# Second attention layer: max products spread unevenly over the turns, decay exponents made in PSUM ahead of the last step, value bias folded into x

**Profiler page.** How to read it: one execution, slowest core, us unless ns; L and a number is a source line. 1 busy time by engine, 2 the same in 40 slices (tenths; PEclk the granted TensorE clock), 3 DMA queues, 4 the chain that set the end, 5 groups by cost and what they waited for, 6 DMA issues and landing times.

```text
span 1310.8 us, 25420 instructions
## 1 busy us (share of the span) xinstructions
PE 1223.3 (93%) x8927; PEld 632.4 (48%) x8927; DVE 1035.8 (79%) x2258; ACT 853.9 (65%) x1142; POOL 648.1 (49%) x364
## 2 busy tenths in 40 slices
PE   7989799999999999979999869999999999998887
PEld 4656444454454456435666521344444444445543
DVE  3347899999999982269999659788888888875676
ACT  3444367667767766456777264589889889895513
POOL 2236513322390040029999136477777777775600
PEclk9999899999999999999999975699999999998998
DMA  6887696576655501106666778145345354400000
GB/s 203 288 262 236 180 205 149 135 174 170 139 127 111 99 6 67 41 0 194 209 200 199 187 197 166 19 81 99 77 88 95 71 99 86 80 1 25 1 1 17
DMA packets 98926, 156.82 MB, mean 120 GB/s; under 512 B 9552, under 2 KB 56400, under 8 KB 98304
## 3 DMA queue, kind: packets, MB, share of 16 engines
q1 hardware_dynamic: 95600, 147.65, 45.5%
q10 hardware_dynamic: 3216, 7.71, 2.0%
HBM read 112.37 MB, written 42.95 MB: 118 GB/s over the span
## 4 chain that ended last, share of the span: by engine, by line
PE 71%; DVE 9%; issue 7%; ACT 5%; DMA 3%; POOL 2%; SPq 2%; ACTq 0%; POOLq 0%; DVEq 0%
PE PS L623 17%; PE PS L573 16%; PE PS L604 16%; PE PS L322 6%; PE PS L313 5%; DMA v_ones<-Pz 2%; ACT Pz L745 2%; PE PS L1033 2%; DVE Pz L666 2%; PE PS L597 1%; PE PS L452 1%; ACT Pz L743 1%; SPq L300 1%; PE PS L894 1%; DVE Kz L1152 1%
## 5 line engine op out<-in xcount | busy, mean ns | idle before, releaser
L745 ACT ACTIVATE Pz<-PS 128x1024 f32<-128x1024 f32 x488 | 475.7, 1021 | 162.4 <-PE PS L604 156.8
L573 PE MATMUL PS<-Kz,Qz 96*128 96x512 bf16 x1024 | 370.8, 402 | 21.0 <-DMA Qz<-q_parts 10.4
L666 DVE CUSTOM_DVE_ANT_0 Pz<-PS,Tz 128x512 bf16<-128x512 f32 x512 | 334.2, 689 | 50.4 <-PE PS L573 49.0
L763 POOL TENSOR_TENSOR Pz<-Pz 128x1024 int32<-128x1024 int32 x128 | 303.1, 2369 | 130.1 <-ACT Pz L745 129.6
L604 PE MATMUL PS<-Qz,Kz 99*128 99x256 bf16 x2048 | 316.0, 275 | 9.7 <-ACT Pz L743 3.0
L663 DVE TENSOR_REDUCE mx<-PS 128x1 f32<-128x512 f32 x448 | 289.6, 686 | 22.7 <-PE PS L573 22.0
L623 PE MATMUL PS<-Pz,Vz 128*17 128x256 f32 x4096 | 272.8, 384 | 2.6 <-POOL Pz L763 2.4
L604 PEld LDWEIGHTS PS<-Qz,Kz 99*128 99x128 bf16 x2048 | 189.8, 98 | 130.0 <-issue 41.7
L573 PEld LDWEIGHTS PS<-Kz,Qz 96*128 96x128 bf16 x1024 | 99.5, 98 | 182.7 <-DVE mx L666 74.7
L623 PEld LDWEIGHTS PS<-Pz,Vz 128*17 128x17 f32 x4096 | 94.3, 97 | 144.8 <-issue 77.0
L1218 POOL TENSOR_SCALAR Tz<-Pz 128x1024 bf16<-128x1024 int32 x16 | 58.1, 3628 | 151.7 <-DMA Pz<-in_mask_pieces 151.7
(11 more groups left out here) (228 smaller groups left out, 1327.5 us busy)
## 6 DMA issues: line engine op xcount, KB each, us to landing
k_parts<-Pz SPq DMA_DIRECT2D x192, 128.0 KB
Kz<-k_parts SPq DMA_DIRECT2D x64, 384.0 KB, 4.8
Kz<-k_parts SPq DMA_DIRECT2D x64, 256.0 KB, 5.6
Vz<-v_ones SPq DMA_DIRECT2D x56, 272.0 KB, 6.0
v_ones<-Pz SPq DMA_DIRECT2D x16, 544.0 KB, 3.9
Kz<-k_parts SPq DMA_DIRECT2D x64, 128.0 KB, 5.9
Pz<-in_mask_pieces SPq DMA_DIRECT2D x16, 512.0 KB, 7.0
Pz<-in_ctxT SPq DMA_DIRECT2D x16, 512.0 KB, 3.7
```

The lines of the kernel that those rows point to most:

```text
L573: e.matmul(PS[:, unit_bank(L, k, u) if bank is None else bank, :], Qz[0:ROWS, o:o + 128], Kz[b][0:ROWS, hh, c * CH:c * CH + CH], start=Tru ...
L666: e.tensor_tensor_reduce(junk[:, u % 3, :], ps, masks[:, tt, c * CH:c * CH + CH], 1.0, LOWEST, ALU.add, ALU.max, to).then_inc(sem("at_seen ...
L745: m = e.activation(probs(i), PS[:, 2 * (i % 2):2 * (i % 2) + 2, :].rearrange("p a n -> p (a n)"), ACT.Exp)
L763: e.tensor_tensor(to, to, shown[:, i // 2:i // 2 + 1, :].broadcast_to([128, HG, T]), ALU.mult)\
```

**Starting point.**

| what | us |
|---|---|
| time, median of 3 runs (lowest to highest) | 1310.87 (1310.12 to 1314.37) |
| the profiled execution's own time / its span | 1312.64 / 1310.8 |
| busy in the span: TensorE / VectorE / ScalarE / GpSimd | 1223.3 / 1035.8 / 853.9 / 648.1 |
| the same in 1100 to 1120 us, inside the second layer's steps | 19.80 / 17.56 / 17.63 / 15.79 |
| the same in 1180 to 1200 us, early in its last step | 15.59 / 9.91 / 11.63 / 14.09 |

**Computes.**

```python
def _L1_xattn_ref(query, key, value, mask, Wq, bq, Wk, bk, Wv, bv, Wo, bo):
    Q = query @ Wq.T + bq; K = key @ Wk.T + bk; V = value @ Wv.T + bv      # then split in 16 heads of 16
    energy = einsum('bhqd,bhkd->bhqk', Q, K) / sqrt(16)
    energy = where(mask == 0, -1e20, energy)
    attention = softmax(energy, axis=-1)
    x = einsum('bhqk,bhkd->bhqd', attention, V)
    return x.transpose(0, 2, 1, 3).reshape(b, -1, 256) @ Wo.T + bo

def _wkv_scan(time_decay, time_first, k, v):      # in the part after it; k is not used in a step
    def step(carry, kv):
        aa, bb, pp = carry
        ww = time_first + pp;   p = maximum(pp, ww)
        e1 = exp(pp - p);       e2 = exp(ww - p)
        wkv_t = (e1 * aa + e2 * vt) / (e1 * bb + e2 + 1e-06)
        ww2 = time_decay + pp;  p2 = maximum(pp, ww2)
        e1b = exp(pp - p2);     e2b = exp(ww2 - p2)
        return (e1b * aa + e2b * vt, e1b * bb + e2b, p2), wkv_t
```

**Patch.** The table of the second layer's units is replaced: mostly four units a turn, five in every fourth, one in turn 13. In the last step ScalarE lays masks as in the others. The two casts and the spreading copy on VectorE become reductions over one element. The decay exponents are computed in one go, ahead of the normalisation, with PSUM tiles as operands, as min(difference, 0) in place of a maximum and two subtractions, and ScalarE takes their exponentials from tile 8 on instead of tile 20. The value bias, before added to each normalised group, is multiplied by the output weights ahead of the attention and added to the row that x gets.

```diff
 UNITS_AT = (((1, 1, 1),) + ((1, 2, 2), (1, 1, 2)) * 6 + ((1, 0, 1), (1, 1, 2), (0, 0, 1)),
-            ((1, 1, 2),) * 16)
+            ((1, 2, 1), (1, 2, 1), (1, 2, 1), (1, 2, 2)) * 3 + ((1, 2, 1), (0, 0, 1), (1, 1, 2), (1, 1, 2)))
 def masked_by_act(k, i):
-    return i % 2 == 1 and i % 8 != 1 and k < STEPS - 1
+    return i % 2 == 1 and i % 8 != 1
 # at_dve_top
-            e.tensor_copy(mparts[:, 0, :], mneg[:, :]).then_inc(sem("at_top"), 1)
+            e.tensor_reduce(mparts[:, 0, :], mneg[:, :].unsqueeze(2), AX.X, ALU.max).then_inc(sem("at_top"), 1)
...
-            e.tensor_copy(mparts[:, 1, :], mres[:, :]).then_inc(sem("at_top"), 1)
+            e.tensor_reduce(mparts[:, 1, :], mres[:, :].unsqueeze(2), AX.X, ALU.max).then_inc(sem("at_top"), 1)
 # at_act_step
-                if i == NT - 12 and L == 1 and k == STEPS - 1:
+                if i == 8 and L == 1 and k == STEPS - 1:
                     tm_act_decay(e)
 # fin_pe_early
             if j == 1:
+                if L == 1:
+                    e.wait_ge(sem("tm_exponents"), 1)
 # fin_dve_part
-            e.tensor_copy(zwide[:, 0:hi - lo].rearrange("p (a m) -> p a m", m=32),
-                          zr[:, 0:w].unsqueeze(2).broadcast_to([128, w, 32])).then_inc(sem("fin_zwide"), 1)
-            if L == 1 and n < KC + 1:
-                tm_dve_exponents(e, 2 * n)
+            e.tensor_reduce(zwide[:, 0:hi - lo].rearrange("p (a m) -> p a m", m=32),
+                            zr[:, 0:w].unsqueeze(2).unsqueeze(3).broadcast_to([128, w, 32, 1]), AX.X, ALU.max)\
+                .then_inc(sem("fin_zwide"), 1)
             e.wait_ge(sem("fin_zb"), len(FIN_PARTS) * L + n + 1)
             o = OT[:, g, lo:hi]
-            i_ = e.tensor_tensor(o, o, PS[:, 7, 0:hi - lo], ALU.mult)
-            if L == 1:
-                link(e, i_)
-                i_ = e.tensor_scalar(o, o, col(CBV + g), None, ALU.add)
-            i_.then_inc(sem("fin_o"), 1)
-            if L == 1 and n < KC + 1:
-                tm_dve_exponents(e, 2 * n + 1)
+            e.tensor_tensor(o, o, PS[:, 7, 0:hi - lo], ALU.mult).then_inc(sem("fin_o"), 1)
 
         def fin_dve_early(e, L):
+            if L == 1:
+                tm_dve_exponents(e)
             for n in range(4):
                 fin_dve_part(e, L, n)
 # the exponents
+        ppsum = PS[:, 5, 0:AW]
+        zeros = PS[:, 7, 0:T]
+        dd = PS[:, 7, T:2 * T]
+        ww = Tz[:, 23552:23552 + 2 * T].bitcast(F32)
+        xe = [tile3(z.rearrange("p a n -> p (a n)"), o, KC, T) for z in (xn, xnT) for o in (0, 512)]
+        def tm_dve_exponents(e):
+            def step(i_):
+                link(e, i_)
+            step(e.memset(zeros, 0.0))
+            for c in range(KC):
+                step(e.memset(ppsum[:, 0:1], -10000.0))
+                step(e.tensor_tensor_scan(ppsum[:, 1:AW], col(CDP + c).broadcast_to([128, T]), zeros, -10000.0,
+                                          ALU.add, ALU.add))
+                for ct, fa, fb_ in ((CTF, xe[0], xe[1]), (CTD, xe[2], xe[3])):
+                    step(e.tensor_scalar(ww, ppsum[:, 0:T], col(ct + c), None, ALU.add))
+                    step(e.tensor_tensor(dd, ppsum[:, 0:T], ww, ALU.subtract))
+                    mark(e.tensor_scalar(fa[:, c, :], dd, 0.0, None, ALU.min))
+                    step(e.tensor_scalar(fb_[:, c, :], dd, -1.0, 0.0, ALU.mult, ALU.min))
+            e.sem_inc(sem("tm_exponents"), 1)
 # tm_act_decay
-            for t in (e1, e2, e1b, e2b):
-                f = t.rearrange("p c t -> p (c t)")
-                e.activation(f, f, ACT.Exp).then_inc(sem("tm_factors"), 1)
+            for t, of in zip((e1, e2, e1b, e2b), xe):
+                e.activation(t.rearrange("p c t -> p (c t)"), of.rearrange("p c t -> p (c t)"), ACT.Exp).then_inc(sem("tm_factors"), 1)
 # VectorE, ahead of the second attention
             dve.wait_ge(sem("ln_norm"), 4 * RT)
+            dve.wait_ge(sem("bv_ps"), 1)
+            link(dve, dve.tensor_tensor(bo_row, bo_row, PS[:, 5, 0:D], ALU.add))
 # TensorE, ahead of the second attention
             q_pe(pe, 1, 3)
+            pe.wait_ge(sem("ld_wo1"), 64)
+            pe.wait_ge(sem("mix_r"), RT // 2)
+            for g in range(NG):
+                m = pe.matmul(PS[:, 5, 0:D], col(CBV + g).broadcast_to([128, 128]), wo_pad[:, g, :],
+                              start=(g == 0), stop=(g == NG - 1))
+            m.then_inc(sem("bv_ps"), 1)
```

More of the change, by code:

```diff
@@ L923, in fin_dve_part, with fin_dve_early @@
             link(e, e.reciprocal(zr[:, 0:w], PS[:, 7, 0:w]))
-            e.tensor_copy(zwide[:, 0:hi - lo].rearrange("p (a m) -> p a m", m=32),
-                          zr[:, 0:w].unsqueeze(2).broadcast_to([128, w, 32])).then_inc(sem("fin_zwide"), 1)
-            if L == 1 and n < KC + 1:
-                tm_dve_exponents(e, 2 * n)
+            e.tensor_reduce(zwide[:, 0:hi - lo].rearrange("p (a m) -> p a m", m=32),
+                            zr[:, 0:w].unsqueeze(2).unsqueeze(3).broadcast_to([128, w, 32, 1]), AX.X, ALU.max)\
+                .then_inc(sem("fin_zwide"), 1)
             e.wait_ge(sem("fin_zb"), len(FIN_PARTS) * L + n + 1)
             o = OT[:, g, lo:hi]
-            i_ = e.tensor_tensor(o, o, PS[:, 7, 0:hi - lo], ALU.mult)
+            e.tensor_tensor(o, o, PS[:, 7, 0:hi - lo], ALU.mult).then_inc(sem("fin_o"), 1)
+        def fin_dve_early(e, L):
             if L == 1:
-                link(e, i_)
-                i_ = e.tensor_scalar(o, o, col(CBV + g), None, ALU.add)
-            i_.then_inc(sem("fin_o"), 1)
-            if L == 1 and n < KC + 1:
-                tm_dve_exponents(e, 2 * n + 1)
-        def fin_dve_early(e, L):
+                tm_dve_exponents(e)
             for n in range(4):
@@ L1322, in build @@
         e1, e2, e1b, e2b, rden = (tile3(K0, 1536 + 512 * j, KC, T) for j in range(5))
-        pp = K0[:, 4096:4096 + KC * AW].rearrange("p (c t) -> p c t", c=KC)
         bb = K0[:, 4612:4612 + KC * AW].rearrange("p (c t) -> p c t", c=KC)
[L1325 to L1328, removed]
+        ppsum = PS[:, 5, 0:AW]
[3 more added lines that the diff above has]
+        xe = [tile3(z.rearrange("p a n -> p (a n)"), o, KC, T) for z in (xn, xnT) for o in (0, 512)]
         den = tile3(K0, 6920, KC, T)
@@ L1341, in v3 @@
             return t.rearrange("p (b t) -> p b t", b=B)
-        def tm_dve_exponents(e, n):
+        def tm_dve_exponents(e):
             def step(i_):
                 link(e, i_)
[L1348 to L1365, removed]
+            step(e.memset(zeros, 0.0))
[9 more added lines that the diff above has]
+            e.sem_inc(sem("tm_exponents"), 1)
         def tm_dve_decay(e):
@@ L1373, in tm_dve_decay @@
             for c in range(KC):
+                step(e.memset(bb[:, c, 0:1], 0.0))
                 step(e.tensor_tensor_scan(bb[:, c, 1:AW], e1b[:, c, :], e2b[:, c, :], 0.0, ALU.mult, ALU.add))
```

**Estimate beforehand.** Steps were taken as bound by hand-offs between TensorE, VectorE and ScalarE, none far from full. Gains of 10.5 us over seven steps and 7 in the last sum to 17.5, giving 1294 us, between 1284 and 1305.

**Outcome.** Faster: a run takes 0.78% less time than it did.

The changed kernel takes 1303.8 us (median of 8 runs, 1298.83 to 1307.03) against 1313.56 us for the kernel before in the same runs (1310.12 to 1316.48): a ratio of 0.9922, 95% interval 0.9904 to 0.9941, so about 10 us or 0.8% faster. The profiled executions have spans of 1301.9 and 1310.8 us.

A forecast was written before the change was run, and what follows sets the result against it.

The forecast's parts named there:

- The steps: Second layer's attention steps: 1.5 us gained a step, 10.5 us over seven, after longer turns elsewhere eat the rest.
- the 1.28 us that the prediction read: Turn closing the next step's maxima: TensorE held 1.28 us by a product waiting for the passes behind the cast.
- The worry about the turns with a fifth product: Mask-laying turns: three a step each cost a 690 ns pass, seven steps lose 14.5 us, 1318 us; slower had chance 0.06.
- The cast: 128x8 cast opening the split at the closing, 0.83 us: making it another operation is worth some 0.6 us.
- The last step: Step without products: TensorE's 5.3 us of masks and 3.0 us of stall, partly overlapping other waits, counted as 7 us.
- Handing the masks to ScalarE: Last step: 24 mask matmuls of 0.22 us go to ScalarE, which has time, taking 5.3 us off TensorE.
- the old stall: Last step: TensorE waits 3.03 us for attention rows behind the decay exponents; making these ahead removes most of it.
- The folded bias: Value bias: a few matmuls and one addition before the attention against one addition behind it, counted as nothing.

**Why the prediction was right in direction and too high in size.**

The prediction was 1294 us, a gain of 17.5: 10.5 over the steps and 7 in the last one. The kernel became about 10 us faster, 1303.8 us. Direction and range hold; both terms were too large. The range (1284 to 1305) holds by 1.2 us and with luck: about 2.2 us came from a gain that was not counted, and without it the time would have been some 1306.

(A step has sixteen turns of two context tiles. In it TensorE makes 64 products for the row maxima, each followed by a max pass on VectorE; the closing is the reduction that ends this search, in turn 13.)

**The main cause: the uneven table of products.** In the traces, the stretches behind the first closing became 7.6 us shorter with the whole change: 2.8 up to the second closing, 3.2 over the six further steps, 2.1 in the last stretch, less 0.6 behind it. The table alone, put into the kernel before, takes 7.9 us off them (3.0, 3.3 and 1.5). Everything else, with the old table, takes off 4.6. So the two halves overlap. With one edit of the rest taken back, the masks of the last step, 11.0 us are off: what the rest gives on top of the table was lost there, as told below. In whole times the table alone is 4.7 us faster (ratio 0.9964, interval 0.9949 to 0.9979) and the rest 5.6 us (0.9957, 0.9943 to 0.9971). These multiply to the whole ratio, 0.9922, but that is no proof that they add: the trace of the table alone lost 3.5 us ahead of the first closing, before anything that it changes, and why stays open.

**The steps: right mechanism, 0.56 us a step where 1.5 were counted.** A step shrank from 50.0 to 49.4 us. The turn that closes the maxima did lose its stall (the 1.28 us that the prediction read are the wait of a weight load; the matmul behind it waited 0.89): 4.16 us became 2.91. But the turn behind it grew from 3.15 to 3.85. There ScalarE copies the new rows into the queries for 1.20 us, and with the stall gone it has no idle time before or after this copy, so the next exponentials and a product wait for it. More than half of what the closing gave went into that wait, which the prediction did not look for. The worry about the turns with a fifth product was mis-sized as well: they grew by 0.22 us, one more matmul, not by a max pass of 0.69, and the turns with a new order of products (1, 5 and 9) gained 0.19 each, which nearly cancels it.

**A gain that was not counted.** The new table leaves nine products in place of twelve to run ahead of the first step. The stretch from the first closing to the second shrank by 2.8 us, of which a step's 0.56 leaves 2.2. Nearly all of it lies ahead of the first value products, which come 11.8 us behind the closing in place of 13.9. It is not the products alone: before, the granted clock was at half in all of this stretch (0.50), in the changed kernel it came back within it (0.64 on the mean). A kernel with the new table and the clock at half all the way took 12.5 us. So 1.4 us, two max passes of 0.69, go with the fewer products, and 0.7 with the clock. The shorter stretch came with the new table in every kernel that had it (50.4 us or less against 53.2 and 53.4).

**The cast: wrong.** Some 0.6 us a step were expected from another form of the 0.83 us cast. The reduction does take 0.16 us, but the subtraction behind it went from 0.17 to 0.71 us: the wait changed its instruction. With the new table and the casts left alone a step takes the same 49.4 us; with the old table the reductions are worth 0.2. The wait stands while GpSimd multiplies a tile by the mask for 2.4 us, and ends with it to 0.02 us in both kernels. The Trainium skill, "SBUF — State Buffer", section "Who interferes with whom", says that a `tensor_reduce` never contends with GpSimd for their shared port on this chip, while a `tensor_tensor` with both inputs in SBUF contends with GpSimd's reads. This case agrees: the reduction takes 161 to 163 ns every time, the subtraction behind it 168 to 710.

**The last step: the stall went as predicted, and with the masks on ScalarE the clock gave most of it back.** The stretch from the last closing of the maxima to the last attention output went from 68.3 to 66.2 us, 2.1 and not 7. Handing the masks to ScalarE was counted as a gain of 5.3 us of TensorE's matmuls; in the trace it is a loss. With the masks back on TensorE and all else changed the stretch takes 62.2 us, so the other parts of the change gave 6.1 and the masks took 4.0. Two things come with ScalarE laying masks. TensorE waits for it before scores, 6.6 us in all against 1.1 with the masks back, the longest 2.05 us behind the exponentials of the decay. And the granted clock falls from 1.00 to half, 1.2 GHz, for 10.4 us of the stretch; with the masks back it stays full there.

What the lower clock costs is seen in two pairs of kernels with the same last step, which differ in the table alone. The kernel before had 6.8 us at half clock and took 68.3 us, with the new table 3.6 and 66.8. The changed kernel had 10.4 and took 66.2, with the old table 6.8 and 64.6. That is nearly 0.5 us for each microsecond at half clock. By it, as an estimate, the changed kernel's 10.4 us at half clock cost some 5 us, more than the whole 4.0: at a full clock ScalarE's masks would have been a gain of about 1 us. The pairs also show that the stretch varies by 1.6 us with an identical last step, so of the 2.1 us it can't be said what is the last step's own.

Why the clock falls where it does stays open. It stayed full until at most 2 us ahead of the last output in the three kernels in which TensorE laid the masks and the spreading copy was a reduction, and fell earlier in the five others. But in two kernels with the same masks and the same waits in turn 1 it fell in turn 2 in one alone. Moving the decay's exponentials from tile 8 to tile 20 removed the fall behind them, though TensorE then waits 2.36 us at tile 20; it cost 2.1 us in the turn they moved to, and the fall in turn 2 stayed.

How much of this shows in the whole is less sure: 1301.5 us with the masks back against 1303.8, with intervals that overlap, and 0.7 us of it are lost behind the step, where the clock then falls instead.

**What removed the old stall.** The prediction blamed the decay exponents, in SBUF between the parts of the normalisation, for TensorE's wait of 3.03 us. With the masks on TensorE, putting the exponents back cost 2.1 us (64.3 us), with a wait of 0.57 us on TensorE and no fall of the clock; putting the bias addition back instead cost nothing in the turns of the step. So neither makes that stall alone. The durations tell the rest: from the reciprocal to the finished rows VectorE took 8.6 us ahead of the 3.03 us wait, and 6.0 ahead of the 0.57 us one. The exponents were no shorter there; missing were the bias addition of 1.90 us and 1.1 us of the spreading copy. So the exponents were a part of the stall, but alone they make 0.6 of its 3.0 us; the other 2.5 took the copy and the addition in the same chain. This is argued from durations: neither the copy alone nor a pair of the three was put back.

**The folded bias: right that it counts for little.** With the addition back, turns 1 to 14 of the last step take the same 47.4 us.

**What to carry to other kernels.**

When a stall between engines that are 79 to 99% busy is removed, look one turn further for the engine that then has no idle time left; here ScalarE's 1.20 us copy took back more than half. Taking work off TensorE can lose time where its clock then falls: with 24 small matmuls kept on it, the last step was 4.0 us shorter, and by the estimate above the lower clock was all of that. An operation that only waits, seen as a long time on a tiny tile, hands its wait to the next one unless that one can avoid it too: 0.83 us on the cast became 0.71 on the subtraction. Two halves of a change that multiply to the whole need not add: here their gains overlapped in the steps and in the last stretch.

**What was not expected of the hardware.**

With a PSUM operand the 256-wide operations of the exponents took 0.41 to 0.48 us each beside a busy GpSimd; their forms in SBUF took 0.34 to 2.5 us in the kernel before. The scan of the decay with both inputs in SBUF took 2.65 and 2.90 us in the changed kernel and 0.89 and 0.69 in the one before. The three longer ones overlapped a multiplication by the mask on GpSimd and ended some 0.5 us behind it; the one of 0.69 had started ahead of GpSimd's next.
